# Expert stages: the gate's weights get a load and a semaphore of their own, and TensorE's wait for the other constants moves to the start of the shared expert

**Profile.** The page is one execution under the profiler, slowest core; times in us unless marked ns, Lnnn a source line. Parts: engine busy times, 40 slices in busy tenths (PEclk is TensorE's granted clock), DMA queues, the critical chain, the costliest instruction groups (busy, mean ns, idle before and its releaser), DMA issues. The chain is left out here.

```text
span 3434.0 us, 56018 instructions
## 1 busy us (share of the span) xinstructions
PE 2872.3 (84%) x19677; PEld 2103.5 (61%) x19677; DVE 1905.0 (55%) x4956; ACT 1691.4 (49%) x3782; POOL 543.9 (16%) x530
## 2 busy tenths in 40 slices
PE   6999999999978788578789875567998969996897
PEld 5777777777667567456556532455794545554685
DVE  6776777667557523677756647556013754334233
ACT  6676666666554222367667737333333335554221
POOL 2111011101123142100000000001110013333422
PEclk8999999999989799889999988767998989998898
DMA  3111111111100268400100000062993010001386
GB/s 129 47 38 37 38 47 38 38 38 38 38 24 2 87 212 299 140 1 2 43 17 11 2 1 0 1 106 99 337 341 121 1 54 26 26 26 62 132 284 206
DMA packets 143173, 273.48 MB, mean 80 GB/s; under 512 B 50576, under 2 KB 105104, under 8 KB 138032
## 3 DMA queue, kind: packets, MB, share of 16 engines
q1 hardware_dynamic: 126544, 237.60, 21.5%
q0 software_dynamic: 8688, 23.78, 1.9%
q10 hardware_dynamic: 7664, 8.51, 0.8%
HBM read 222.11 MB, written 47.74 MB: 79 GB/s over the span
## 5 line engine op out<-in xcount | busy, mean ns | idle before, releaser
L3019 ACT ACTIVATE L0a_ex<-bank,L0a_nb 128x128 f32<-128x128 f32 x512 | 145.2, 367 | 126.9 <-PE bank L2948 126.3
L1438 POOL TENSOR_TENSOR L3x_p<-L3x_p,L3x_rsum 128x512 f32<-128x512 f32 x128 | 130.6, 1040 | 415.4 <-DVE L3x_rsum L1509 415.4
L3285 DVE TENSOR_TENSOR L0a_ru<-bank,L0a_um 128x512 f32<-128x512 f32 x128 | 88.1, 688 | 179.0 <-PE bank L2940 164.6
L1491 DVE CUSTOM_DVE_ANT_0 L3x_s<-bank,L3x_bias 128x512 f32<-128x512 f32 x128 | 87.1, 681 | 177.4 <-PE bank L1263 177.4
L3276 DVE SCALAR_TENSOR_TENSOR L0a_xf<-L0a_xc,L0a_conv,L0a_xf 128x256 f32<-128x256 f32 x432 | 178.7, 481 | 9.2 <-ACT L0a_xf L3081 7.7
L3197 POOL TENSOR_TENSOR L0a_sum_sq<-L0a_sum_sq,L0a_sq 128x512 f32<-128x512 f32 x56 | 73.1, 1305 | 698.9 <-ACT L0a_sq L3116 698.9
L2862 PE MATMUL bank<-x_feat,L0a_wx 128*128 128x256 f32 x576 | 138.3, 392 | 4.1 <-ACT L0a_xc L3068 4.1
L2948 PE MATMUL bank<-L0a_ru,L0a_vm 128*128 128x512 f32 x256 | 137.8, 621 | 0.0
L2905 PE MATMUL bank<-x_feat,L0a_wz 128*128 128x256 f32 x512 | 118.4, 382 | 8.5 <-DVE L0a_yacc L3376 6.2
L1491 DVE CUSTOM_DVE_ANT_0 L1x_s<-bank,L1x_bias 128x256 f32<-128x256 f32 x256 | 94.3, 418 | 54.2 <-PE bank L1263 45.2
L2862 PEld LDWEIGHTS bank<-x_feat,L0a_wx 128*128 128x128 f32 x576 | 108.6, 195 | 25.3 <-issue 7.0
(11 more groups left out here) (707 smaller groups left out, 7438.6 us busy)
## 6 DMA issues: line engine op xcount, KB each, us to landing
L2f_wt<-in_L2f_w SPq DMA_DIRECT2D x23, 2180.0 KB, 10.4
L0f_wt<-in_L0f_w SPq DMA_DIRECT2D x39, 898.0 KB, 6.2
L3f_wt<-in_L3f_w SPq DMA_DIRECT2D x39, 768.0 KB, 5.2
L0a_wx<-in_L0a_wx SPq DMA_DIRECT2D x72, 256.0 KB, 3.1
L0a_wz<-in_L0a_wz SPq DMA_DIRECT2D x32, 512.0 KB, 4.2
L2a_band<-conv_taps SPq DMA_DIRECT2D x4, 2048.0 KB, 21.9
context_keys_values<-L2f_zeros ACTq DMA_DIRECT2D x32, 256.0 KB, 4.0
L0f_xs<-rows_by_expert SPq DMA_DIRECT2D x39, 128.5 KB, 3.5
```

The costliest lines, as they stand in the source:

```text
L1438: nc.gpsimd.tensor_tensor(p_, p_, rsum[g // n % 2][:, g % n, :].to_broadcast([P, NK]), ALU.mult).then_inc(sig("divided"), 1)
L1491: ins = vec.tensor_tensor_reduce(out=s[:, at:at + nk], in0=bank[:, at:at + nk], in1=bias[r % 2][:, e, :], scale=-scale, scalar=3e38, op0=A ...
L3019: last = a(ex[g % 3][:, j, b * P:(b + 1) * P], bank[:, at:at + P], ACT.Exp, bias=nb[r % 2][:, b, h:h + 1])
L3285: rv.empty(vec.tensor_tensor(ru[g % 2][:], bank[:].rearrange("p (j t) -> p j t", j=2), um[:].unsqueeze(1).to_broadcast([P, 2, T]), ALU.mult))
```

**Starting point.**

| what | us |
|---|---|
| time, median of 3 runs | 3429.82 |
| the profiled execution's own time | 3435.59 |
| its span | 3434.0 |
| TensorE busy (L0f, L2f and L3f are three of twelve stages) | 2872.3 (84%) |
| TensorE's idle time before its first L499: L0f, L3f | 15.08, 17.40, ended by a load's landing |
| the same in L2f | 8.62, ended by VectorE's L732 |
| first product of the shared expert on GpSimd (L695): L0f, L3f | starts 1193.19, 3196.91 |
| second product (L695): L0f, L3f | starts 1197.33, 3201.23 |
| first scatter (L704): L0f, L3f | starts 1198.77, 3202.68 |
| TensorE's granted clock, L0f: 1165 to 1190, 1190 to 1193, 1193 to 1198 | 0.50, 0.75, 1.00 |
| TensorE's granted clock, L3f: 3169 to 3190, 3190 to 3196, 3196 to 3200 | 0.50, 0.58, 1.00 |

**Task.**

```python
# hidden_states = layernorm(x)
logits = x.astype(jnp.float32) @ gate_w.astype(jnp.float32).T      # 2048 x 8
scores = jax.nn.softmax(logits, axis=-1)
topk_w, topk_idx = jax.lax.top_k(scores, K)                        # K = 2
topk_w = topk_w / (topk_w.sum(-1, keepdims=True) + 1e-20) * RSF
...
g = jnp.einsum('nh,eih->nei', x, we_gate)
u = jnp.einsum('nh,eih->nei', x, we_up)
eo = jnp.einsum('nei,ehi->neh', jax.nn.silu(g) * u, we_down)
y = jnp.einsum('neh,ne->nh', eo, comb)
sh = jax.nn.silu(x @ ws_gate.T) * (x @ ws_up.T) @ ws_down.T        # the shared expert
return (y + sh).reshape(orig_shape)
```

**Change tried.** The gate's weights leave the list `pairs`. SyncE loads them first, as before, but on the semaphore `gate_loaded`. TensorE no longer waits ahead of its first transpose; it waits for `gate_loaded` ahead of the first product with the gate (n == 1), and for the other constants behind the logits, ahead of the shared expert's first product. VectorE's wait keeps its place, for the list without the gate. It holds for L0f, L2f and L3f.

```diff
-        pairs = [(gate[:], w[f"{tag}_gate"]), (iota[:], w["iota64"][:, 0:S]), (tri[:], w["tri_strict_ones"]),
+        pairs = [(iota[:], w["iota64"][:, 0:S]), (tri[:], w["tri_strict_ones"]),
                  (row_ids[:], w["row_ids"][:, 0:top, :]), (spare_ids[:], w["spare_ids"][:, 0:S])]
...
             @block.sync
             def _(sp):
+                sp.dma_start(gate[:], w[f"{tag}_gate"]).then_inc(sig("gate_loaded"), 16)
                 for to, come_from in pairs:
                     sp.dma_start(to, come_from).then_inc(sig("loaded_sp"), 16)
...
-                pe.wait_ge(sig("loaded_sp"), 16 * len(pairs))
                 for n in range(NBLK + 1):
                     if n < NBLK:
                         pe.wait_ge(sig("normed"), n + 1)
...
                             t_ring.fill(last)
+                    if n == 1:
+                        pe.wait_ge(sig("gate_loaded"), 16)
                     if n:
                         pe.wait_ge(t_ring.emptied, KD * n)
...
                 last.then_inc(sig("logits"), 1)
                 pe.wait_ge(sig("tri16"), 1)
+                pe.wait_ge(sig("loaded_sp"), 16 * len(pairs))
                 if shared:
                     rise_shared(0, [0])
```

**Predicted.** Each expert stage was taken to open as one chain from TensorE's first transposes through logits and scatter, started late by constants in L0f and L3f. 7.5 us won less about 0.6 gave 6.9 us: 3422.9 us, between 3418.5 and 3428.0.

**Outcome.** New time over old: 0.9984, so close to no change.

The changed kernel takes 3426.47 us (median of 20 runs, 3419.87 to 3435.8), against 3431.26 us (20 runs, 3427.19 to 3438.51) for the kernel before. The ratio is 0.9984, with a 95% interval from 0.9978 to 0.9990: 5.5 us less, between 3.4 and 7.5. The predicted 3422.9 us stood against the first three runs of the kernel before (3429.82 us): 6.9 us less.

A forecast was written before the change was run, and what follows sets the result against it.

The forecast's parts named there:

- main step: Start of L0f and L3f: removing TensorE's wait for the last constants brings the logits 4.4 and 3.1 us earlier.
- The second wait: Behind the logits: the constants moved there have landed by 1165.4 and 3169.4, so it costs nothing.
- The scatter moves with the logits: Stage heads, L0f and L3f: GpSimd's products and scatter move with the logits, used 4.4 and 3.1 us earlier.
- The zero fills: Ahead of the scatter in the stage heads: they do not stand in its way; no size given.
- The clock term: Shared expert's first eight matmuls: full clock may come only about 1189 and 3194, costing up to 0.7 us per stage.
- three more semaphores: Semaphores added by the change: clearing them costs perhaps 0.2 us.
- faster by over 0.2%: Whole kernel: chance 0.51, against 0.44 for within 0.2% and 0.05 for slower.
- The other side: Shared expert's second group: pause keeps the clock at 1.2 GHz, giving about 3438 us; chance of slower 0.05.

**Why the prediction was right in its main step, and where it missed.**

**Main cause.** TensorE no longer waits for the landing of the shared expert's constants before its first transposes. The stretch from the stage's start to the first scatter became 4.3 us shorter in L0f (44.8 to 40.5 us) and 3.0 us in L3f (43.4 to 40.4 us), and this 7.3 us is on the path that sets the time: the loop over the experts' tiles began as much earlier, 46 us behind the first scatter in L0f and 44.5 us in L3f before and after. The kernel became 5.5 us faster (3.4 to 7.5 us by the ratio 0.9984, interval 0.9978 to 0.9990). With the wait lengthened instead, so that the two stretches grew by 22.6 us, the kernel took 20.3 us more (12.4 to 27.8), so most of a shift of the head reaches the end. With the change in L0f alone or in L3f alone, that stage's stretch shortened by 4.3 or 3.0 us and the other's kept its length within 0.2 us; the kernel took 3.8 us less (7.9 less to 0.3 more) and 6.5 us less (2.4 to 11.0), intervals that hold the stretch's gain but are too wide to weigh the two stages against each other.

**Which part of the wait was worth something.** TensorE started 5.9 us earlier in L0f and 4.6 us in L3f, but only 4.3 and 3.0 us arrived at the logits, because TensorE then paused 1.46 us for the second block. The prediction took this from L2f, where TensorE had always waited for VectorE's blocks: 22.0 us from first transpose to use of the logits with a pause for the second block, against 20.6 us without. It forecast 4.4 and 3.1 us and nothing in L2f; the traces show 4.30, 3.03 and 0.00 us. It held.

**The second wait costs nothing.** The forecast was that the wait for the other constants, moved behind the logits, finds them landed. So it was: TensorE went from the last product with the gate to the shared expert's first (L420, 1179.12) with no pause. It held.

**The scatter moves with the logits.** The forecast was that GpSimd's products and scatter follow the logits. From the first use of the logits to the first scatter it took 12.76 us in L0f before and 12.76 us after; in L3f 12.66 and 12.67 us. The zero fills of the scatter's target, which were forecast not to stand in its way, did not: where TensorE's wait was lengthened to them it ended 23.7 us behind the stage's start in L0f and 22.6 us in L3f, well ahead of a scatter at 40 us. It held.

**The clock term: the rise did not come late.** The prediction took off up to 0.7 us in each stage, because with the pause the rise to the full clock might come only 26 us behind the second block, about 1189 and 3194, and the shared expert's matmuls would run longer. By the granted clock of these stretches of the changed kernel

```profile
1157.00:1180.00 23.00, 21.33 (x97) 0.50 0.73 286
1180.00:1183.00 3.00, 3.00 (x6) 0.61 0.00 0
1183.00:1186.00 3.00, 1.84 (x15) 1.00 0.00 0
...
3182.00:3185.00 3.00, 2.65 (x22) 0.91 0.00 0
```

it rose at about 1182.3 and 3182.5 (0.61 over 3 us is 0.66 us at full clock), 25.1 and 26.8 us behind the first transpose (26.1 and 25.6 us before) and only 21.7 and 23.3 us behind the second block's. The shared expert's first eight matmuls became shorter, not longer: 5.26 us instead of 6.52 us in L0f, about 6.1 instead of 6.33 us in L3f. That bought nothing: the products ahead of the scatter need TensorE's next group, and this waits behind `taken` (VectorE's table of which expert each token goes to), for which TensorE sat idle 1.16 us in L0f and 0.35 us in L3f. So the term should have been nothing here, though it need not be nothing with another rise. Before the change the eight matmuls ended just as `taken` was ready, with no idle time of TensorE between them and the group that reads it, so a later rise would have cost time. And with the wait lengthened, L3f's rise came 2.9 us into the eight matmuls (5.3 us before); GpSimd's first product then began 0.1 us ahead of `taken`, which took 1.30 us instead of 0.29 us, and the scatter came 1.0 us later for it. In the changed kernel's L0f `taken` began 0.1 us ahead of that product (1185.19 against 1185.30) and took 0.29 us.

**The sum.** The forecast was 7.5 us less 0.6 us for the clock and three more semaphores, or 6.9 us; the heads won 7.3 us and the runs say 5.5 us, with an interval from 3.4 to 7.5 that holds both. That the total lies within 1.4 us of the forecast is in part luck: the clock's part of the 0.6 us was not lost, and the semaphores' 0.2 us is shown by no run. Whether some 1.8 us is given back behind the heads stays open: the 20 runs of the changed kernel lie up to 16 us apart. The chances leaned a little to "faster by over 0.2%"; the measured gain is 0.16%.

**The other side.** Slower was said to need the pause to hold the clock at half through the shared expert's second group. The clock was full 3.8 us ahead of that group in L0f (1182.3 against 1186.17) and 2.2 us ahead in L3f (3182.5 against 3184.75), so this did not come up.

**What to carry to other kernels.**

One semaphore for all constants makes the first instruction wait for the load that lands last, needed or not (here the shared expert's `s_down_b` in L0f and `s_down` in L3f). What splitting it is worth is read not from the idle time that it removes (15.08 and 17.40 us in the trace here) but from how long the next thing in the same chain takes to be ready; here a sister stage without that wait gave the new length, 27.7 us, in advance to within 0.1 us. For an effect of some 0.2%, lengthening the wait gives a shift that the scatter of the runs does not hide, where removing it in one stage alone does not, and single traces are compared stretch by stretch, never by their spans.

**What the runs showed of the hardware that was not expected.**

- The time of a loop that loads its weights as it goes is not a constant of the kernel: L0f's loop over the tiles took about 152.5, 147.6, 153.3 and 150.3 us at 276, 285, 275 and 280 GB/s with the same instructions in four kernels, and L2f as a whole between 279.8 and 286.1 us. What sets the rate in a given run was not tried.
- The rise of TensorE's clock came 26.1, 25.6, 25.1 and 26.8 us behind its restart in the kernels before and after. With the wait lengthened it came 23.3 us behind it in L3f and 20.6 us in L0f (about 1197.4), there after a spell at full clock within 1178 to 1186 that ended while TensorE was busy without a break (4.00 of every 4 us). The Trainium skill, "TensorE: Matmul & The Clock Gate", Part 1, says that the number of matmuls a kernel runs at the half clock varies from run to run with the phase at which its work begins. No two traces here show it: where two kernels share a stage's head, their rises lie within 0.3 us of each other (in L0f 26.1 and 25.9, and 25.1 and 25.2; in L3f 25.6 and 25.9, and 26.8 and 26.8). The eight like matmuls that took 6.52, 5.26 and 5.36 us in L0f of three kernels stood behind different starts.
- VectorE's write of `taken` took 0.29 us in nine heads of L0f and L3f and 1.30 us in the tenth, where it began 0.11 us behind a product on GpSimd (1.26 us) and ended 0.15 us behind that product's end. What on the chip ties the two was not tried.
